# The end phase of an attention and expert kernel: last scatter, early loads, and the batches of the last normalization

## The diff under test

Experts 62 and 63 both scatter into `Y[0]`, so that `Y[1]` is complete with expert 61. `Y[1]`'s rows of the first four groups (6, 7, 0, 1) are loaded from then on. For the first seven parts (three and a half groups) TensorE adds these rows itself, by a product with the identity (`one`), ahead of the `over` products; POOL's sums of these parts are gone. `Y[0]`'s rows of these groups and both sums' rows of the others are loaded after expert 63. The last slots of experts 62 and 63 are copied to `OUT95` from ScalarE's queue. The batches of the reciprocal root become five, of 3, 3, 3, 4 and 3 parts, in place of six, of 2, 2, 3, 3, 3 and 3.

```diff
--- before.py
+++ after.py
@@ -29,14 +29,15 @@
 SG, SA = 64.0, 64.0
 
 GROUPS = (6, 7, 0, 1, 2, 3, 4, 5)
-BATCH = ((0, 1), (2, 3), (4, 5, 6), (7, 8, 9), (10, 11, 12), (13, 14, 15))
+BATCH = ((0, 1, 2), (3, 4, 5), (6, 7, 8), (9, 10, 11, 12), (13, 14, 15))
 MIXED = (9, 11, 13, 15)
 PLAIN = [i for i in range(16) if i not in MIXED]
 AHEAD = 2
 REPEATS = 8
-POOL_LAST = ("s0 s1 s2 s3 s4 s5 s6 s7 s8 s9 s10 x0 s11 x1 s12 x2 s13 x3 s14 x4 s15 x5 x6 x7 "
-             "x8 x10 x12 x14").split()
-DVE_LAST = "b0 b1 b2 b3 b4 v9 b5 v11 v13 v15".split()
+HELD = 7
+ONE = 62
+POOL_LAST = ("s7 s8 s9 s10 x0 s11 x1 s12 s13 x2 s14 x3 s15 x4 x5 x6 x7 x8 x10 x12 x14").split()
+DVE_LAST = "b0 b1 b2 b3 v9 b4 v11 v13 v15".split()
 EPS = 1e-5
 RSQRT_MAGIC = float(0x5F3759DF)
 NOSIGN = 0x7FFF7FFF
@@ -357,6 +358,7 @@
         s_o95 = [sem(f"s_o95{i}") for i in range(4)]
         s_ys = [sem(f"s_ys{i}") for i in range(2)]
         s_fl = [sem(f"s_fl{i}") for i in range(NP)]
+        s_f1 = [sem(f"s_f1{i}") for i in range(NP)]
 
         plan = {k: {} for k in ("pe", "act", "dve", "pool", "sp")}
         XC, PO, LC = Chain(s["xc"], plan), Chain(s["po"], plan), Chain(s["lc"], plan)
@@ -897,20 +899,30 @@
                     expert_weights(e + NRING)
                 if e + NB < E:
                     expert_rows(e + NB)
-                eng.wait_ge(s["eow"], e + 1)
-                eng.dma_start(OUT95[e:e + 1, :], OW[CAP - 1:CAP, e % 4, :]).then_inc(s_o95[e % 4], 16)
+                if e < ONE:
+                    eng.wait_ge(s["eow"], e + 1)
+                    eng.dma_start(OUT95[e:e + 1, :], OW[CAP - 1:CAP, e % 4, :]).then_inc(s_o95[e % 4], 16)
                 if 55 <= e < 59:
                     g = e - 55
                     eng.wait_ge(s["eo"], 54)
                     eng.dma_start(x1[g], Xd[g * 512:(g + 1) * 512, :].rearrange("(t p) d -> p t d", p=128)
                                   ).then_inc(s["xr"], 16)
 
-            for k in range(2):
-                eng.wait_ge(s_ya[k], 16 * 32)
-            for g in GROUPS:
-                for k in range(2):
-                    eng.dma_start(fin[g][:, k, :, :], Y[k][g * 512:(g + 1) * 512, :].rearrange(
-                        "(t p) d -> p t d", p=128)).then_inc(s_fl[g], 16)
+            eng.wait_ge(s["eo"], ONE)
+            eng.wait_ge(s_ya[1], 16 * (ONE // 2))
+            def rows(k, g, done):
+                eng.dma_start(fin[g][:, k, :, :], Y[k][g * 512:(g + 1) * 512, :].rearrange(
+                    "(t p) d -> p t d", p=128)).then_inc(done, 16)
+
+            for g in GROUPS[0:4]:
+                rows(1, g, s_f1[g])
+            eng.wait_ge(s["eo"], E)
+            eng.wait_ge(s_ya[0], 16 * (ONE // 2 + E - ONE))
+            for g in GROUPS[0:4]:
+                rows(0, g, s_fl[g])
+            for g in GROUPS[4:8]:
+                rows(1, g, s_f1[g])
+                rows(0, g, s_fl[g])
             for n, g in enumerate(GROUPS):
                 eng.wait_ge(s["fx"], sum(1 for i in PLAIN if i < 2 * n + 2))
                 if any(i < 2 * n + 2 for i in MIXED):
@@ -968,18 +980,20 @@
                 eng.wait_ge(s_ys[k], 16 * ((LATE + 1 - k) // 2))
             eng.wait_ge(s["yi"], 16 * (2 * NP - LATE))
             for e in range(E):
+                k = e % 2 if e < ONE else 0
                 eng.wait_ge(s["eow"], e + 1)
                 eng.wait_ge(s["wix"], e + 1)
                 if e >= 2:
-                    eng.wait_ge(s_ya[e % 2], 16 * (e // 2))
-                eng.indirect_dma_start(Y[e % 2], bass.IndirectOffsetOnAxis(ap=wix[:, e % NB, :], axis=0),
+                    eng.wait_ge(s_ya[k], 16 * (e // 2 if e < ONE else ONE // 2 + e - ONE))
+                eng.indirect_dma_start(Y[k], bass.IndirectOffsetOnAxis(ap=wix[:, e % NB, :], axis=0),
                                        OW[0:CAP, e % 4, :], None, bounds_check=4095, oob_is_err=False,
-                                       compute_op=ALU.add).then_inc(s_ya[e % 2], 16)
+                                       compute_op=ALU.add).then_inc(s_ya[k], 16)
 
             def last_sum(i):
                 g, h = place(i)
                 f = fin[g]
-                eng.wait_ge(s_fl[g], 32)
+                eng.wait_ge(s_fl[g], 16)
+                eng.wait_ge(s_f1[g], 16)
                 eng.tensor_tensor(half(f[:, 0], h), half(f[:, 0], h), half(f[:, 1], h), ALU.add
                                   ).then_inc(s["fa"], 1)
 
@@ -1219,22 +1233,32 @@
 
             eng.wait_ge(s["wtc"], NP)
 
+            def first(i):
+                return "yl" if place(i)[0] >= LATE else "one" if i < HELD else "over"
+
             def last_part(i, part):
                 g, h = place(i)
-                if i >= NL and part != "sum" and (part == "yl" or g < LATE):
+                if i >= NL and part == first(i):
                     if i - NL in MIXED:
                         eng.wait_ge(s["fy"], MIXED.index(i - NL) + 1)
                     else:
                         eng.wait_ge(s["fn"], PLAIN.index(i - NL) + 1)
-                if part == "sum":
-                    eng.wait_ge(s["fa"], i + 1)
+                if part == "sum" and i < HELD:
+                    eng.wait_ge(s_fl[g], 16)
+                elif part == "sum":
+                    eng.wait_ge(s["fa"], i - HELD + 1)
+                elif part == "one":
+                    eng.wait_ge(s_f1[g], 16)
+                    if LB_[i] is bP1:
+                        eng.wait_ge(s["eow"], E)
                 for t in range(2):
                     n = 4 * g + 2 * h + t
                     lhs, rhs = {"yl": lambda: (ident[:, :], YL[g][:, 2 * h + t, :]),
                                 "over": lambda: (W95T[:, n * 128:(n + 1) * 128], OUT95[0:E, :]),
+                                "one": lambda: (ident[:, :], fin[g][:, 1, 2 * h + t, :]),
                                 "sum": lambda: (ident[:, :], fin[g][:, 0, 2 * h + t, :])}[part]()
                     r = eng.matmul(LB_[i % NL][:, t * 256:(t + 1) * 256], lhs, rhs,
-                                   start=(t == 0 and (part == "yl" or part == "over" and g < LATE)),
+                                   start=(t == 0 and part == first(i)),
                                    stop=(t == 1 and part == "sum"), skip_group_check=True)
                 if part == "sum":
                     r.then_inc(s["fp"], 1)
@@ -1242,6 +1266,8 @@
             LATER = [i for i in range(2 * NP) if place(i)[0] >= LATE]
             for i in LATER:
                 last_part(i, "yl")
+            for i in range(HELD):
+                last_part(i, "one")
             for k in range(4):
                 eng.wait_ge(s_o95[k], 16 * E // 4)
             for i in range(NL):
@@ -1366,6 +1392,9 @@
                     eng.wait_ge(s_o95[e % 4], 16 * (e // 4))
                 eng.activation(OW[0:CAP, e % 4, :], bP1[0:CAP, 0:256], ACT.Copy,
                                scale=BE[0:CAP, e % NB, D + e:D + e + 1]).then_inc(s["eow"], 1)
+                if e >= ONE:
+                    eng.wait_ge(s["eow"], e + 1)
+                    eng.dma_start(OUT95[e:e + 1, :], OW[CAP - 1:CAP, e % 4, :]).then_inc(s_o95[e % 4], 16)
 
             for e in range(E + 2):
                 if 0 <= e - 1 < E:
```

## What the kernel has to compute

```python
buf = jnp.zeros((E * C, H), x.dtype).at[slot].set(x[tok]).reshape(E, C, H)
g = jnp.einsum('ech,emh->ecm', buf, Wg)
u = jnp.einsum('ech,emh->ecm', buf, Wu)
out = jnp.einsum('ecm,ehm->ech', jax.nn.silu(g) * u, Wd).reshape(E * C, H)
yk = out[slot].reshape(T, K, H)
y = jnp.sum(yk * topk_w[..., None].astype(yk.dtype), axis=1)
shared = jax.nn.silu(x @ Sg.T) * (x @ Su.T) @ Sd.T
return (y + shared).reshape(B, S, H)
...
x = x + _layernorm(_L0_ffn_ref(_layernorm(x, axis=-1), ...), axis=-1)
```

## Where the time went without the edit

| | |
|---|---|
| three runs, us | 1332.34, 1341.65, 1344.0; median 1341.65 |
| the profiled execution, us | 1335.77, its span 1334.0 |
| mean granted TensorE clock in it | 0.992 |
| busy in the span | PE 90%, DVE 65%, ACT 62%, POOL 70% |
| last scatter of an expert issued at | 1281.06 us |
| loads of the sums issued | from 1284.47 us, eight groups |

### Its profile

How to read it: one execution, slowest core, us unless ns; L and a number is a source line. 1 busy time by engine, 2 the same in 40 slices (tenths; PEclk the granted TensorE clock), 3 DMA queues, 4 the chain that set the end, 5 groups by cost and what they waited for, 6 DMA issues and landing times.

```text
span 1334.0 us, 25318 instructions
## 1 busy us (share of the span) xinstructions
PE 1199.8 (90%) x7852; PEld 840.0 (63%) x7852; DVE 871.5 (65%) x2297; ACT 825.1 (62%) x2128; POOL 931.4 (70%) x1130
## 2 busy tenths in 40 slices
PE   2798989999899999999999998999886999899995
PEld 1465656666566666666666665666553578777973
DVE  5799557688768758876876887777576533232326
ACT  2566668777776877777677777767765333233413
POOL 2897546668877986887788688779864634444557
PEclk9999999999999999999999999999998999999998
DMA  7584796755554454445444444433434659898676
GB/s 236 141 220 107 184 233 154 169 105 119 118 119 100 93 99 101 82 83 104 86 82 91 90 81 77 88 74 75 89 74 140 193 170 253 232 241 220 132 202 226
DMA packets 364678, 182.68 MB, mean 137 GB/s; under 512 B 287440, under 2 KB 343222, under 8 KB 364544
## 3 DMA queue, kind: packets, MB, share of 16 engines
q1 hardware_dynamic: 344960, 166.18, 52.8%
q0 software_dynamic: 16416, 11.70, 4.9%
q10 hardware_dynamic: 3168, 3.15, 0.7%
HBM read 75.32 MB, written 64.69 MB: 105 GB/s over the span
## 4 chain that ended last, share of the span: by engine, by line
PE 36%; DVE 21%; DMA 14%; POOL 13%; issue 8%; ACT 5%; SPq 1%; POOLq 0%; ACTq 0%; DVEq 0%
PE bank L1053 7%; DMA PT<-PH 6%; PE bank L1024 6%; DMA Y<-W,wix 6%; PE bank L1068 6%; POOL P L954 4%; POOL PH L959 4%; DVE nm L1442 4%; PE bank L1039 4%; PE bank L1085 3%; POOL BUF L707 3%; PE bank L1193 3%; PE bank L1206 2%; DVE O L1448 2%; PE bank L1117 2%
## 5 line engine op out<-in xcount | busy, mean ns | idle before, releaser
L954 POOL TENSOR_SCALAR P<-P,rr 128x256 f32<-128x256 f32 x512 | 249.3, 498 | 142.0 <-DVE rr L1438 135.3
L1295 ACT ACTIVATE P<-bank,nm 128x256 f32<-128x256 f32 x512 | 237.6, 469 | 154.4 <-DVE nm L1442 147.3
L959 POOL TENSOR_TENSOR PH<-P,PH 128x512 f16<-128x512 f32 x256 | 295.7, 1170 | 18.5 <-ACT PH L1304 17.7
L1024 PE MATMUL bank<-RB,W 128*128 128x512 f16 x1076 | 257.1, 381 | 9.2 <-ACT Sx L636 4.3
L707 POOL DMA_INDIRECT BUF<-RT,ix x192 | 199.3, 1038 | 84.2 <-issue 41.0
L1053 PE MATMUL bank<-RB 128*128 128x256 f32 x1024 | 244.0, 381 | 3.6 <-issue 2.0
L1068 PE MATMUL bank<-PT,RB 128*128 128x256 f16 x1536 | 196.7, 273 | 34.4 <-DMA PT<-PH 30.8
L1442 DVE TENSOR_REDUCE nm<-bank 128x2 f32<-128x512 f32 x256 | 174.7, 683 | 49.8 <-PE bank L1053 49.2
L1068 PEld LDWEIGHTS bank<-PT,RB 128*128 128x128 f16 x1536 | 145.3, 98 | 93.4 <-DMA PT<-PH 47.8
L1053 PEld LDWEIGHTS bank<-RB 128*128 128x128 f32 x1024 | 184.6, 190 | 26.8 <-issue 3.8
L1304 ACT ACTIVATE PH<-P 128x512 f16<-128x512 f32 x256 | 161.3, 630 | 54.1 <-POOL P L954 38.4
(11 more groups left out here) (200 smaller groups left out, 1647.9 us busy)
## 6 DMA issues: line engine op xcount, KB each, us to landing
RB<-in_ewT SPq DMA_DIRECT2D x24, 352.0 KB
BUF<-zrow SPq DMA_DIRECT2D x4, 1926.0 KB, 8.5
W<-BUF SPq DMA_DIRECT2D x64, 120.4 KB, 4.5
HT<-in_ewT SPq DMA_DIRECT2D x18, 352.0 KB
HT<-in_wc SPq DMA_DIRECT2D x24, 256.0 KB, 4.7
HT<-in_ws SPq DMA_DIRECT2D x24, 256.0 KB, 5.0
Y<-zrow SPq DMA_DIRECT2D x10, 512.0 KB, 3.6
RB<-in_ewd SPq DMA_DIRECT2D x24, 176.0 KB
```

The lines of the kernel that those rows point to most:

```text
L954: r = eng.tensor_scalar(p, p, rr[:, w % 4, t:t + 1], SP_, ALU.mult, ALU.mult)
L959: eng.tensor_tensor(PH[:, w % 2, 1, :], P[:, w % 2, :], PH[:, w % 2, 0, :], ALU.subtract).then_inc(s["pl"], 1)
L1024: r = eng.matmul(bk_[:, :], W[:, m, a, c * 2048 + h * 128:c * 2048 + (h + 1) * 128], XT[:, bp % 2, b, c, :], start=(k == 0), stop=(k == n ...
L1295: r = eng.activation(P[:, u % 2, t * 256:(t + 1) * 256], bS[u % 2][:, t * 256:(t + 1) * 256], ACT.Exp, bias=nm0[:, u % 4, t:t + 1], accum_ ...
```

## Forecast, written ahead of the run

TensorE's in-order queue was taken to bound the end phase: adds done 1290.2, overflow and filler to 1300.5, first bank free 1308.4, pieces 20.1 us to 1328.5 instead of 1320.0. About 8.5 us more gave 1349 us, range 1338 to 1357.

## Timing with the edit

Change in run time: +1.4%.

The changed kernel takes 1360.47 us in the median of ten runs (1348.58 to 1367.27), the kernel before 1340.28 us (1332.34 to 1344.0). The ratio is 1.0137 with a 95% interval of 1.0097 to 1.0177: slower by 18.4 us by the ratio and 20.2 by the medians. The ten runs and the two other executions on record fall into two groups: five at 1348.6 to 1352.9 us with a mean granted clock of 0.983 to 0.985, and seven at 1359.6 to 1367.3 us with 0.970 to 0.976. Nothing lies between 1352.9 and 1359.6. The profiled execution (1366.72 us, span 1365.0, clock 0.971) is of the second group, near its upper end.

The account below looks back on a forecast made before the run.

Parts of the forecast that it names:

- The adds would wait for loads, and the overflow products and fillers would come behind them, no longer in a wait: TensorE's queue after expert 63: seven identity adds wait for loads, then overflow 6.3 us and filler 3.7 us, until 1300.5.
- The adds' four loads take 8.6 us from issue: Second sum's loads, end phase: start near 1280.7, four such loads took 8.6 us, seventh add done near 1290.2.
- The sum that puts the end of overflow products and fillers at 1300.5: TensorE, end phase: seventh add done near 1290.2, then overflow 6.3 and filler 3.7 us, giving 1300.5.
- The first bank comes free 32.2 us after the mark (1308.4): First batch after 1300.5: three sums 3.2 us, statistics 0.8, aggregate and root 3.0, ScalarE 0.95; first bank free at 1308.4.
- Nineteen pieces of 1.06 us, 20.1 us, pace TensorE to its end: TensorE after 1308.4: nineteen remaining pieces of 1.06 us (0.73 and 0.33), 20.1 us together, end at 1328.5 instead of 1320.0.
- The saved transfers and POOL sums save nothing: End phase: the six us of transfer and seven POOL sums that the change saves save nothing.
- The scatter chain is 1.6 us longer: Last experts' scatters: first sum's rows come 1.6 us later through the longer chain, but are there by 1300.5.
- Behind the last sum nothing changes: After TensorE's end: the same last batch of three stands behind it as before.
- About 8.5 us in all: Whole kernel: grows by about 8.5 us, with TensorE's end at 1328.5 in place of 1320.0.
- The chance of slower by over 1%: Whole kernel: slower by over 1% was given 0.15, within 1% 0.80, faster by over 1% 0.05.

## Review

### Why the prediction was right and where it failed

The main cause of the measured loss is TensorE, in two parts of about the same size, 10 us each of the 20.2 between the medians.

**First, its queue.** Seven adds that wait for loads were put ahead of 6.3 us of overflow products and 3.7 us of filler matmuls. In the kernel before, this work filled the wait for the loads; in the changed one it stands behind it. With both of TensorE's waits filled with extra matmuls, so that the clock never fell, the changed kernel took 1348.7 us against 1338.5, a ratio of 1.0085 [1.0053, 1.0117]; from the start of the last expert's second product to the end its trace has 67.3 us, 9.5 more than before. With the overflow products put ahead of the adds and the second wait filled, 5.7 of these 9.5 us were left, and without the fillers ahead of the first sum 2.2. That last kernel took 1343.5 us against 1338.6, a ratio of 1.0027 [1.0004, 1.005].

**Second, its clock.** A piece is here the overflow product or the sum of one part of 256 rows. In seven of twelve executions, to judge by their mean clock of 0.970 to 0.976 against 0.983 to 0.985, the clock fell to 1.2 GHz in a wait of 2.3 us ahead of the first piece that needs a freed bank. The profiled one shows it: the clock stayed down, and from there to its last sum it needed 37.6 us, where the kernel before needed 20.3 (1320.04 - 1299.70). Five matmuls in that wait took the median from 1360.5 to 1353.7, and six batches in place of five, which shorten the wait to 1.3 us, to 1348.3. The clock also fell in the first wait, the 4.4 us ahead of the adds: filling that one too brought the first sum 3.2 us nearer in the trace, and the median to 1348.7.

Point by point:

- *The adds would wait for loads, and the overflow products and fillers would come behind them, no longer in a wait.* Right. The first sum came 27.8 us after the start of the last expert's second product (the mark from which all times of this list are counted), against 15.2 before. The forecast had 24.3 (1300.5 - 1276.2), and with both waits filled it was 24.2.
- *The adds' four loads take 8.6 us from issue.* Right for the transfers (issued from 1283.34 us on, and the DMA engines are idle again from 1292), but the adds weren't done 14.0 us after the mark: they ended at 18.0, as the clock had fallen in the 4.4 us that TensorE waited for the first rows, and the first four adds took 6.57 us and not 3.62. With both waits filled they ended at 14.4. The sum that puts the end of overflow products and fillers at 1300.5 gives 1300.2 (1290.2 + 6.3 + 3.7); this changes nothing.
- *The first bank comes free 32.2 us after the mark (1308.4).* 31.8 with both waits filled, 35.5 as the kernel stands.
- *Nineteen pieces of 1.06 us, 20.1 us, pace TensorE to its end.* **This is the step that failed.** That they pace the end is right, and with the clock kept they took 20.0 us. But their price was read from a kernel whose TensorE never stood idle for more than 0.8 us in this phase, and carried over into one where it stands idle for 4.4 and for 2.3. In the profiled execution they took 37.6 us. The forecast's own numbers leave TensorE at rest between the sixth sum (1300.5 + 6.4 = 1306.9) and the first piece that takes a freed bank (1308.4), and it didn't ask what the clock does there. Here the clock, 1.00 from 1296 us on, read 0.50 from 1314. The second wait was also longer than the 1.5 us of the forecast, since four sums whose rows are already there run back to back in 3.62 us, 0.9 each and not 1.06.
- *The saved transfers and POOL sums save nothing.* Right for the end, though not for every step. Behind the adds TensorE waits neither for POOL nor for a transfer, and its first sums run 0.9 us apart, where POOL's sums had let two of them through every 3.0 us. So from the first sum to the first piece in a freed bank it took 8.3 us before, 7.7 in the changed kernel, and 6.7 with six batches: the larger first batch takes most of this gain back. With the overflow products ahead of the adds, the second wait filled and the fillers gone, that piece was still 1.0 us later than before and not earlier.
- *The scatter chain is 1.6 us longer.* Too little, and of no weight here. The scatter of expert 63 was issued 5.8 us after that of expert 62 (1282.82 and 1288.58, with the early loads running beside the transfer), and `Y[0]`'s loads start 14.1 us after the mark, against 8.3 us for the first loads before. Their rows still come in time for TensorE: even with the fillers gone, the first sum started without a wait, 4.4 us after their first loads were issued.
- *Behind the last sum nothing changes.* Off by 1.5 us at the full clock (15.5 and not 14.0). With six batches it is 14.3. With five, in the batch of four, VectorE waits 0.97 us for ScalarE ahead of part 9 and reaches the last batch's statistics 0.6 us after the last sum, where with six batches it is there 0.6 us before.
- *About 8.5 us in all.* With the clock kept it is about 10: 10.2 with both waits filled, and five executions of the changed kernel at 1348.6 to 1352.9. That the forecast's 1349 us lies so near them is in part luck: on the median of 1341.65 that it had, its 8.5 us give 1350, and that median came out at 1340.28 in ten runs. The range (1338 to 1357) held these and not the other seven, and a second likely case of 1360 and more was missing in it. The chance of slower by over 1% was put at 0.15, and this is what came.

The Trainium skill, in "TensorE: Matmul & The Clock Gate", section "HAM oscillation — how this bites in real kernels", tells of a kernel in which each wait for a transfer between bursts of matmuls puts TensorE's clock back to half, so that the next burst starts slow. The trace agrees in the first wait, 4.4 us for loaded rows: 1.00 to 0.50, and 6.57 us for 3.62 behind it. The second wait, 2.3 us for ScalarE, was shorter and lost the clock as well, in seven executions of twelve by their mean clocks. The Trainium skill, in the same page's section "What's actually happening", says that the point at which the clock rises differs from run to run of one kernel; that the same wait here lost the clock in seven executions and kept it in five may be of this kind, which no run here shows.

What stays open: why the clock didn't come back in the 37.6 us behind the second wait, though it did so behind the first. The Trainium skill, in the section "What's actually happening" of the same page, has a sustained busy stretch lift the clock; by the records TensorE is busy throughout these 37.6 us and the clock reads 0.50, so here the measurement decides. Only one of the seven slow executions was profiled, so where the clock fell in the other six, and for how long, is judged from their mean clocks and times alone. The cost of the scatters into one sum, of the changed order of POOL's sums and additions in the diff, and of the last slots' copies from ScalarE's queue was not run by itself; with the overflow products first, the second wait filled and the fillers gone, all that is left of the change costs 0.7 us up to the last sum and 1.5 behind it in the trace.

### What to carry to other kernels

An engine that works through its queue in order turns work that filled a wait into work on the path as soon as something that waits is put ahead of it. Look at what stands behind a new wait, useful work and fillers alike. On TensorE a wait costs twice: its own length, and the pieces behind it if the clock falls. So price the pieces at either level whenever the change makes a gap, and expect that the times may split into two groups. When a time has a spread that it didn't have before, list the granted clock of each run beside it before anything else.

### What the hardware showed that was not expected

By the mean clocks, a wait of 2.31 us lost the clock in seven of twelve executions of the changed kernel and in three of four with the overflow products first; a wait of 1.29 us lost it in none of four. Once it had fallen in the second wait, it stayed down: in the windows from 1314 to 1350 us TensorE is busy throughout by the records, each piece with 0.65 us of issue idle ahead of its weight loads, and the clock reads 0.50. The adds from 1287.20 us on, whose rows show no such idle time, began at 0.50 too, and the clock read 1.00 from 1296 on. Pieces of the same kind, begun at 1.00, ran at 1.00 for 20 us in the kernel before. No run changed the pieces, so what would have brought the clock back is not shown. And the issue time itself doubled as the clock halved, from 0.33 to 0.65 us, so that a piece cost 2.0 us, where a doubled weight load alone would make it 1.7 (1.35 + 0.33).
